# Rounds of eight tiles whose uses belong to the round ahead, in a two-layer graph attention kernel, with guard sums and finishing steps placed at other steps

### What does this kernel compute?

```python
scores = (Wh @ a1)[:, None] + (We @ a2)[None, :]
e = jnp.where(scores > 0, scores, ALPHA * scores)
e = jnp.where(adj > 0, e, NEG_BIG)
attention = jax.nn.softmax(e, axis=1)
entity_emb_weighted = attention @ entity_embs
h_prime = entity_emb_weighted + item_embs
return jax.nn.elu(h_prime)
...
x = _layernorm(x + _L0_gnn_ref(x, L0_gnn_entity_embs, adj, L0_gnn_W, L0_gnn_a), axis=-1)
x = _layernorm(x + _L1_gnn_ref(x, adj, L1_gnn_W, L1_gnn_a), axis=-1)
```

### Which lines change?

In the rounds of eight tiles, TensorE's order was: three fills, four uses of the round before, three fills, the counts, two fills, four uses of this round. It becomes two fills, four uses, three fills, four uses (all eight of the round before), three fills, the counts. Group 1 joins groups 0 and 7 in a list `LATE`: the guard sums for the next group stand at step 16 of group 1 instead of step 4, in a bank of their own, with the copy, the guard arithmetic and the spreads behind them at 20, 24 and 28. In group 7 these stand 4 steps earlier than before. The five banks are primed and their first five scores made before the guard arithmetic of group 0. The query products of the other groups go in pieces half as large. VectorE's three row sums of a finished group move from steps 2, 7, 12 to step 31 of the group before and steps 3, 7; the exponential of `exp_neg` moves from step 28 to 25 and `make_weights1` from 16 to 12; `keep_acc` from 4 to 5. The copies of the guard and denominator sums are numbered anew to fit.

```diff
--- before.py
+++ after.py
@@ -50,17 +50,20 @@
     TILES = (range(T), range(SPLIT), range(SPLIT, T))
 
 
-    TURN_AT, KEEP_ATTENDED_AT, KEEP_DEN_AT, TURN_DEN_AT, DEN_AT = 4, 8, 8, 8, 17
-    GUARD_SUMS_AT, KEEP_SUMS_AT, TURN_GUARD_AT = 16, 20, 20
-    GUARD_AT = (17, 24)
-    S_AT, KEEP_S_AT = (16, 24), (20, 28)
-    U_AT, KEEP_U_AT = (24, 28), (27, 31)
+    KEEP_ACC_AT = 5
+    TURN_AT, KEEP_ATTENDED_AT, KEEP_DEN_AT, TURN_DEN_AT = 4, 8, 8, 8
+    LATE = (0, 1, G - 1)
+    DEN_AT = {G - 1: 14}
+    GUARD_SUMS_AT, KEEP_SUMS_AT, TURN_GUARD_AT = {G - 1: 12}, {G - 1: 16}, {G - 1: 16}
+    GUARD_AT = {0: 24, 1: 24, G - 1: 20}
+    S_AT, KEEP_S_AT = {0: 24, 1: 24, G - 1: 20}, {0: 28, 1: 28, G - 1: 24}
+    U_AT, KEEP_U_AT = {0: 28, 1: 28}, {0: 31, 1: 31, G - 1: 28}
     SUM_AT = 4
-    OWN_ROWS_AT, OWN_AT = 15, 19
-    EXP_NEG_AT = 28
-    WEIGHTS_AT = 16
-    OTHERS_AT = (2, 5, 8, 11, 14, 17)
-    ROWS_AT, LAST_ROWS_AT = (2, 7, 12), (1, 5, 9)
+    OWN_ROWS_AT, OWN_AT = 11, 12
+    EXP_NEG_AT = 25
+    WEIGHTS_AT = 12
+    OTHERS_AT = (5, 7, 9, 11, 13, 15, 17, 19, 21)
+    ATTENDED_ROWS_AT, ROWS_AT = T - 1, (3, 7)
     LAST_ATTENDED_AT = 5
     LAST_AT, LAST_PACE = 9, 2
     LAST_EXP_NEG_AT, LAST_WEIGHTS_AT = 12, 20
@@ -260,7 +263,7 @@
         def guard_bank(m):
 
 
-            return acc[m % 2] if m in (1, FIRST, LAST) else sums
+            return acc[m % 2] if m - 1 in LATE or m == LAST else sums
 
         def row_bank(m):
 
@@ -268,23 +271,23 @@
 
         def guard_copy(m):
 
-            return m if m < FIRST else 9 if m == FIRST else 11
+            return m if m < 2 else 3 if m == 2 else m + 1 if m < FIRST else 10 if m == FIRST else 12
 
         def den_copy(m):
 
-            return m + 2 if m < G - 1 else (10, 12, 13)[m - G + 1]
+            return 2 if m == 0 else m + 3 if m < G - 1 else (11, 13, 14)[m - G + 1]
 
         def sums_out(c):
 
-            return score[0] if c == 13 else acc[(0, 1, 0, 1, 0, 1, 0, 1, 0, 0, 1, 1, 0)[c]]
+            return score[0] if c == 14 else acc[(0, 1, 0, 0, 1, 0, 1, 0, 1, 0, 0, 1, 1, 0)[c]]
 
         def rows_of(g):
 
             return 3 * g + (g > OWN_GROUP)
 
-        def due(pair, n):
-
-            return pair[n in (0, G - 1)]
+        def due(at, n, otherwise):
+
+            return at[n] if n in at else otherwise
 
         def by_tile(rows):
 
@@ -599,15 +602,15 @@
             keep_u(0)
             for k in range(STEPS):
                 n, jt = divmod(k, T)
-                if n > 0 and jt == TURN_AT:
+                if n > 0 and jt == KEEP_ACC_AT:
                     keep_acc(n - 1)
                 if n == G and jt == TURN_AT:
                     keep_sums(den=G - 1)
                 if n > 0 and jt == (KEEP_ATTENDED_AT if n < G else LAST_ATTENDED_AT):
                     keep_attended(n - 1)
                 if 0 < n < G and jt == KEEP_DEN_AT:
-                    keep_sums(guard=n + 1 if n < G - 1 else None, den=n - 1)
-                if n in (0, G - 1) and jt == KEEP_SUMS_AT:
+                    keep_sums(guard=None if n in LATE else n + 1, den=n - 1)
+                if n in LATE and jt == due(KEEP_SUMS_AT, n, 20):
                     keep_sums(guard=n + 1)
                 if n == 0 and jt == SUM_AT + QUADS:
                     keep_sum(0)
@@ -634,9 +637,9 @@
                         keep_attended(FIRST)
                     if jt == SPLIT + 5:
                         exp_parts()
-                if n < G and jt == due(KEEP_S_AT, n):
+                if n < G and jt == due(KEEP_S_AT, n, 20):
                     keep_s(n + 1)
-                if n < G and jt == due(KEEP_U_AT, n):
+                if n < G and jt == due(KEEP_U_AT, n, 27):
                     keep_u(n + 1)
                 exp_step(k)
             keep_acc(LAST)
@@ -669,7 +672,7 @@
 
             def other_queries():
 
-                room = few_products.shape[1]
+                room = few_products.shape[1] // 2
                 dve.wait_ge(nodes_in, 16)
                 for first in range(GT, T, room):
                     tiles = slice(first, min(first + room, T))
@@ -1033,13 +1036,16 @@
             dve.wait_ge(first_nodes_in, 16)
             mine(project(x[:, 0:GT, :], QUERIES, s_col[:, 0:GT], products[:, 0:GT, :]))
             offsets(0, slice(0, GT))
+            dve.wait_ge(primed, 1)
+            for k in range(BANKS):
+                score_step(k)
             dve.wait_ge(dve_step, steps[0])
             for _ in guard(0):
                 pass
-            dve.wait_ge(primed, 1)
             for k in range(STEPS):
                 n, jt = divmod(k, T)
-                score_step(k)
+                if k >= BANKS:
+                    score_step(k)
                 if k == 0:
                     others = other_queries()
                 if k in OTHERS_AT:
@@ -1047,16 +1053,17 @@
                 if jt == 0:
                     guards = guard(n + 1) if n < G else last_results()
                     dens_ahead = denominators(n - 1) if 0 < n < G else iter(())
-                rows_at = ROWS_AT if n < G else LAST_ROWS_AT
-                if n >= 2 and jt in rows_at:
-                    sum_rows(n - 2, rows_at.index(jt))
+                if n >= 2 and jt in ROWS_AT:
+                    sum_rows(n - 2, 1 + ROWS_AT.index(jt))
+                if 0 < n < G and jt == ATTENDED_ROWS_AT:
+                    sum_rows(n - 1, 0)
                 if n == OWN_GROUP + 2 and jt == OWN_ROWS_AT:
                     sum_rows(OWN_GROUP, 3)
-                if jt >= DEN_AT:
+                if jt >= due(DEN_AT, n, 17):
                     next(dens_ahead, None)
-                if n < G and jt >= due(GUARD_AT, n):
+                if n < G and jt >= due(GUARD_AT, n, 17):
                     next(guards, None)
-                    if n in (0, G - 1):
+                    if n in LATE:
 
                         next(guards, None)
                 if n == G - 1 and jt == OWN_AT:
@@ -1087,7 +1094,7 @@
                 if m == 1:
 
                     pe.wait_ge(sum_kept, 1)
-                elif m >= FIRST:
+                elif m - 1 in LATE or m == LAST:
 
                     pe.wait_ge(den_read, m - 1)
                 tiles = TILES[part]
@@ -1108,15 +1115,14 @@
             def turn_sums(c):
 
                 pe.wait_ge(sums_kept, c + 1)
-                if 2 <= c <= 8:
-
-                    pe.wait_ge(attended_made, c - 1)
-                if c in (guard_copy(FIRST), guard_copy(LAST)):
-
-                    pe.wait_ge(den_read, G - 1 if c == guard_copy(FIRST) else G)
-                if c in (den_copy(G - 1), den_copy(FIRST)):
-
-                    pe.wait_ge(attended_made, G if c == den_copy(G - 1) else FIRST + 1)
+                for m in range(FIRST + 1):
+                    if c == den_copy(m):
+
+                        pe.wait_ge(attended_made, m + 1)
+                for m in (2, FIRST, LAST):
+                    if c == guard_copy(m):
+
+                        pe.wait_ge(den_read, m - 1)
                 for t in range(GT):
                     last = pe.transpose(by_tile(sums_out(c)[:, :])[:, t, :], sums_sb[:, t, :], ident[:, :])
                 last.then_inc(sums_turned, 1)
@@ -1245,23 +1251,23 @@
 
             def beside(n, jt):
 
-                if n < G and jt == due(U_AT, n):
+                if n < G and jt == due(U_AT, n, 24):
                     spread_u(n + 1)
                 if n == 0 and jt == SUM_AT:
                     sum_over_partitions()
                 if 0 < n < G and jt == TURN_AT:
                     turn(n - 1)
-                    if n < G - 1:
+                    if n not in LATE:
                         guard_sums(n + 1)
                 if 0 < n < G and jt == TURN_DEN_AT:
                     turn_sums(den_copy(n - 1))
-                if n in (0, G - 1) and jt == GUARD_SUMS_AT:
+                if n in LATE and jt == due(GUARD_SUMS_AT, n, 16):
                     guard_sums(n + 1)
-                if n in (0, G - 1) and jt == TURN_GUARD_AT:
+                if n in LATE and jt == due(TURN_GUARD_AT, n, 20):
                     turn_sums(guard_copy(n + 1))
-                if n < G - 1 and jt == due(S_AT, n):
+                if n < G - 1 and jt == due(S_AT, n, 16):
                     spread_s(n + 1)
-                if n == G - 1 and jt == due(S_AT, n):
+                if n == G - 1 and jt == due(S_AT, n, 16):
                     spread_own_s()
 
             pe.wait_ge(weights_in, 16)
@@ -1288,26 +1294,26 @@
             pe.matmul(sums[:, 0:2], ones[0:2, :], end_diag[:, :], start=True, stop=True
                       ).then_inc(ends_spread, 1)
             pe.wait_ge(ends_kept, 2)
-            pe.matmul(sums[:, :], ones_b[:, :], u_rows[:, 1, :], start=True, stop=True)
-            guard_sums(0)
-            turn_sums(guard_copy(0))
-
             for i in range(BANKS):
                 last = pe.matmul(score[i][:, :], ones_b[:, :], u_rows[:, 1, :],
                                  start=True, stop=True)
```

(14 more changed lines are left out.)

### Where does the old version spend its time?

The page is one execution under the profiler, slowest core; times in us unless marked ns, Lnnn a source line. Parts: engine busy times, 40 slices in busy tenths (PEclk is TensorE's granted clock), DMA queues, the critical chain, the costliest instruction groups (busy, mean ns, idle before and its releaser), DMA issues.

```text
span 368.4 us, 5523 instructions; the slowest of 8 cores (365.4 to 368.4 us)
## 1 busy us (share of the span) xinstructions
PE 312.5 (85%) x1917; PEld 89.5 (24%) x1918; DVE 284.9 (77%) x533; ACT 209.6 (57%) x363; POOL 172.2 (47%) x248
## 2 busy tenths in 40 slices
PE   3231589994999999999999999999999999969790
PEld 2010222221222322322232222223223222212330
DVE  2750698671599799979979989996999799786625
ACT  0020346580667767677767767686778557645530
POOL 8850000020064665867577585747647565830001
PEclk9999959998799999999999999999999999989786
DMA  7999999999991998599499779900000000000000
GB/s 155 180 177 184 204 173 174 171 169 176 171 165 41 148 163 165 97 154 173 77 155 160 131 127 158 168 7 2 0 2 1 0 3 0 2 0 0 3 0 14
DMA packets 5995, 37.28 MB, mean 101 GB/s; under 512 B 720, under 2 KB 1104, under 8 KB 1744
## 3 DMA queue, kind: packets, MB, share of 16 engines
q0 software_dynamic: 4608, 33.56, 55.3%
q1 hardware_dynamic: 1360, 3.38, 3.5%
HBM read 70.35 MB, written 0.13 MB: 191 GB/s over the span
## 4 chain that ended last, share of the span: by engine, by line
PE 40%; DVE 26%; issue 14%; DMA 11%; POOL 5%; ACT 2%; another core or an unknown queue 1%; POOLq 0%; DVEq 0%; ACTq 0%
PE acc L1148 20%; DVE score L809 18%; DMA edges<-in_adj_dram 7%; PE sums L1161 7%; PE score L1130 6%; DMA x<-in_nodes_dram 4%; PE sums L1102 3%; ACT probs L521 1%; PE acc L1121 1%; DVE heights L771 1%; DVE u_wide L786 1%; DVE u_whole L778 1%; PE acc L1181 1%; DVE heights L767 1%
## 5 line engine op out<-in xcount | busy, mean ns | idle before, releaser
L809 DVE SCALAR_TENSOR_TENSOR score<-s_row,nd_col,edges 128x512 f32<-128x512 f32 x288 | 222.4, 817 | 32.7 <-ACT probs L521 31.0
L521 ACT ACTIVATE probs<-score,d_col 128x512 f32<-128x512 f32 x288 | 181.2, 689 | 92.2 <-PE score L1130 92.0
L1148 PE MATMUL acc<-probs,values 128*64 128x512 f32 x576 | 146.8, 632 | 0.0
L1161 PE MATMUL sums<-probs,den_ones 128*9 128x512 f32 x576 | 69.3, 594 | 0.0
L1130 PE MATMUL score<-u_rows,ones_b 32*128 32x512 bf16 x288 | 54.0, 396 | 11.9 <-DVE score L809 10.3
L1148 PEld LDWEIGHTS acc<-probs,values 128*64 128x64 f32 x576 | 36.2, 141 | 61.9 <-issue 48.5
L334 POOL DMA_DIRECT2D edges<-in_adj_dram x32 | 18.0, 571 | 51.7 <-DVE score L809 50.9
L1130 PEld LDWEIGHTS score<-u_rows,ones_b 32*128 32x128 bf16 x288 | 13.2, 91 | 94.9 <-DVE score L809 64.3
L1102 PE MATMUL sums<-edges,guard_weights 128*8 128x512 bf16 x224 | 15.9, 421 | 18.9 <-DMA edges<-in_adj_dram 16.2
L386 POOL TENSOR_TENSOR tmp_a<-value_sum,dens 128x256 f32<-128x256 f32 x7 | 6.9, 990 | 40.8 <-DVE dens L837 26.9
L466 POOL TENSOR_TENSOR stats<-stats,half_neg 128x4 f32<-128x4 f32 x2 | 2.5, 1230 | 38.6 <-DVE stats L948 38.6
(11 more groups left out here) (190 smaller groups left out, 283.2 us busy)
## 6 DMA issues: line engine op xcount, KB each, us to landing
edges<-in_adj_dram POOLq DMA_DIRECT2D x32, 1024.0 KB, 27.1
values<-in_entities_dram SPq DMA_DIRECT2D x1, 1024.0 KB, 8.0
nodes_T_sb<-in_nodes_T_dram SPq DMA_DIRECT2D x8, 128.0 KB, 9.4
x<-in_nodes_dram SPq DMA_DIRECT2D x1, 896.0 KB, 14.2
x<-in_nodes_dram SPq DMA_DIRECT2D x1, 128.0 KB, 18.4
out_dram<-values SPq DMA_DIRECT2D x1, 128.0 KB, 1.7
w_sb<-n_weights_of_layers_dram SPq DMA_DIRECT2D x1, 98.0 KB, 2.4
```

Of the source, the lines that this page charges most:

```text
L521: nc.scalar.activation(probs[:, k % PROBS, :], score[k % BANKS][:, :], ACT.Exp, bias=d_col[:, layer_of(n), jt:jt + 1], scale=BIG).then_inc ...
L809: dve.scalar_tensor_tensor(out=score[k % BANKS][:, :], in0=s_row[:, n % 2, :], scalar=nd8_col[:, layer_of(n), jt:jt + 1], in1=edges[:, edg ...
L1148: ins = pe.matmul(acc[m % 2][h:h + HALF, :], values[layer_of(n)][:, jt, :], probs[:, k % PROBS, :], start=k < first_step(m) + 2, stop=k >= ...
L1161: last = pe.matmul(sums[q * QUAD:q * QUAD + WINDOWS + 1, :], den_ones[:, :], probs[:, (b * QUADS + q) % PROBS, :], start=b * QUADS == firs ...
```

### How long did it take before?

| | |
|---|---|
| time, median of 3 runs | 369.9 us (369.83 to 370.83) |
| time of the profiled execution | 370.2 us |
| its span, slowest core (core 6) | 368.4 us (all cores 365.4 to 368.4) |
| TensorE matmul busy | 312.5 us, 85% |
| VectorE busy | 284.9 us, 77% |
| ScalarE busy | 209.6 us, 57% |
| GpSimd busy | 172.2 us, 47% |
| chain that ended last | TensorE 40%, VectorE 26%, issue 14%, DMA 11% |

### What did the forecast say?

TensorE was taken to bound the middle groups, busy 31.04 of 31.4 us. Gains of 7.1, 2, 0.5 and 0.3 us less 1.8 us made 8.1 us, so 361.8 us, range 357.5 to 366.5 us.

### Did it help?

Change in run time: +3.8%.

The kernel became slower: 384.2 us (383.5 to 384.3) against 369.9 us, a ratio of 1.038 (95% interval 1.036 to 1.040). The forecast was 361.8 us.

What follows compares the result with a forecast made beforehand.

Steps and rivals of the forecast that it cites:

- The new round has the same cyclic order and gains 2 us in all: TensorE's round: no work removed, but two tiles more from fill to use gain 0.3 us a group, 2 us in all.
- The earlier row sums cost 0.3 us in each of six groups: VectorE's row sums: squares wanted at step 3, some 1.3 us before they can be ready; 1.8 us charged in all.
- The end gains 0.3 us by finishing earlier: End of the kernel: earlier finishing gains perhaps 0.3 us.
- The wait in group 1 goes, 7.1 us: Group 1: moved guard sums spare TensorE the 5.44 us wait for group 2's mask and slow uses, 7.1 us.
- The earlier start brings 0.5 us: Group 0: starting earlier gains only an estimated 0.5 us, as group 1's mask comes by the same full queue.
- The rival named in the prediction: VectorE's waits for GpSimd, 1.3 us at two sums in six groups, reach TensorE in full: 375.6 us; slower given 0.03.

### Why was the prediction wrong?

It forecast 361.8 us and the kernel took 384.2 us.

The main cause of the slowdown: steps on ScalarE and VectorE that wait for TensorE or GpSimd stand too early in their engines' order, ahead of scores and exponentials that were ready. With the new round kept and these steps moved behind what the round lets in, the kernel took 368.3 us against 372.2 us of the kernel before on the same chip, 0.990 instead of 1.038. With all steps as in the changed kernel and TensorE's old round alone put back, two runs took 374.5 and 377.2 us against 372.8 us, 1.005 and 1.012: most of the loss needs the new round together with the steps that did not follow it. The ratios 0.990 and 1.038, each against the kernel before on its own chip, differ by 4.8%, about 17.7 us of 369.9 us.

**The new round has the same cyclic order and gains 2 us in all.** This step failed. The cyclic order is the same, and with the steps following it groups 5 and 6 take 31.43 us against 31.6 us before, 0.2 us less on average where 0.3 us was forecast. But the work beside the round (spreads, transposes, guard sums) kept its place against the uses while the fills moved two tiles ahead. The old round put its spread at step 24 behind the fills up to tile 26, and ScalarE's copy stood ahead of exponential 27: a fit. In the new round fills up to tile 28 come first, and exponentials 27 and 28 stand behind a copy ahead of which ScalarE idles 2.07 us. VectorE then waits 1.21 us for a bank, 0.20 us before. Moving only the copies one or two steps later took 0.9 to 1.0 us off each of groups 2 to 6 and brought the ratio to 1.023. I had read TensorE's order and not the orders of the two engines that meet it. Nor did the round bring its 2 us once the steps followed. Where the bound's row is spread at step 28 (groups 0 and 1, and group 7 with the later steps) it costs 0.68 us of its own, as TensorE has by then filled the group's last tile and waits for the copy. That kernel, whose row sums still came earlier than before, took 368.3 us; with the late guard sums and the new start, but the old round and the old row sums, the kernel took 366.9 us. The Trainium skill says on its page "Trainium Architecture — The Big Picture", section "Inside one NeuronCore", that each engine has its own instruction stream and that they synchronize only through semaphores; the trace agrees, since ScalarE idles 2.07 us although tiles were filled.

**The earlier row sums cost 0.3 us in each of six groups.** The mechanism was right and the term was mis-sized. VectorE was to want the squares 1.3 us too early, and its sum waits 1.19 us for GpSimd in the changed kernel and 1.53 us with the old round alone put back; what was wrong is the share of that which reaches TensorE. Freed early, GpSimd then stood 2.43 us ahead of its load, which waits for the slot's last score, so the squares came no sooner. With the old round but the new steps, groups 2 to 4 take 32.87 us where they take 31.4 to 31.5 us with the old row sums, exponential, weights and copy of the accumulator put back as well: 1.3 to 1.5 us each, and 0.3 us in groups 5 and 6, where GpSimd has no loads left to issue and this wait is absent. In the changed kernel, two steps more for the row sums gave 0.8 us in each of groups 2 to 4. The idle time of VectorE over a group (2.9 us) did not absorb it: the wait falls where TensorE takes each score as soon as it is there, and TensorE waited 1.03 us.

**The end gains 0.3 us by finishing earlier.** This step failed most in size. The stretch behind group 7 came out 0.3 us shorter on the slowest core, by luck, as on five others it grew by 0.6 to 1.0 us; but group 7, whose earlier steps were charged with nothing, lost 8.4 us (33.6 to 42.0 us; 6.5 us by the median over the cores), the largest single loss. Its guard arithmetic was put at step 20, where VectorE stood 4.23 us for transposes, with no scores made ahead; the copy of the own query row stood 3.85 us; the own queries' sum, moved from step 15 to 11, waited 1.74 us for GpSimd with TensorE stopping 1.58 us behind it, where before it had waited 1.82 us and TensorE 0.36 us; and the clock fell to 0.57 and 0.65 behind such gaps. Putting back its steps alone gave 38.8 us and putting back the old round alone 39.7 us (37.7 and 38.1 us by the medians over the cores). Both together, with the old row sums, exponential, weights and copy of the accumulator too, gave 33.6 us, and later steps in the new round 33.1 to 33.8 us. The two causes overlap: the early steps are early in either round, and the steps of before are early in the new one.

**The wait in group 1 goes, 7.1 us.** This step held. Late guard sums and the new start alone took 366.9 us against 372.2 us (0.986), and group 1 8.3 us less. In the changed kernel group 1 shows 5.15 us of it; with the old round put back it takes another 2.8 us less (32.20 us), so what it lacks went to the steps that did not follow the round.

**The earlier start brings 0.5 us.** It brought nothing. The first fills came at 43.49 us instead of 42.80 us, behind a first mask that ended its wait at 37.14 us instead of 36.64 us. The mask of group 1, ready without a wait before on this core, was then waited for, 1.09 us in the changed kernel and 2.23 us with only the new start and the late guard sums of group 1. That the full queue would hold it was foreseen; even the rest was not there. The 2.7 us that the stretch up to group 1 lost came later: the counts behind the guard sums of group 1 start at 65.45 us against 65.58 us before, and after them TensorE waits 1.03 and 0.49 us for scores and 0.68 us for the copy of the bound's row.

**The rival named in the prediction** was that waits for GpSimd at two sums in six groups reach TensorE in full, 375.6 us. It had the right side and a true wait, but sums two steps later gave back only 0.8 us of the 2.1 us that each of groups 2 to 4 lost, and nothing in group 7; the copies and the guard arithmetic, which wait for TensorE, are not in it.

What stays open: how much of the last step in group 7 is the guard arithmetic, how much the copies and the last group's copy at step 4 instead of 5; they were moved together. Groups 2 to 4 keep 0.85 us over groups 5 and 6 with the row sums at 5 and 9; sums at still later steps were not tried in the new round. With the row sums two steps later alone, group 7 took 2.0 us more by the median over the cores; no run separates why.

### What carries over to other kernels?

When the order of work on one engine is shifted, list every instruction of the other engines that waits for it and ask which tiles will be ready by then; a copy must stand behind all of those, not behind those of the old order. Idle time of an engine over a whole round is no reserve where a neighbour takes each result at once. And a change of many constants is best made in parts: here one part was worth 1.4% and lay hidden under 5%.

### What did the runs show of the hardware?

A wait does not lengthen the instruction that waits: the copy of the bound's row is 0.59 us long whether 2.07 or 0.91 us of idle time stand ahead of it. The Trainium skill says on its page "Perfetto Trace Analysis", section "DVE / Act Engine Instruction (TENSOR_ADD, Activation, etc)", that the reported start is when the instruction begins to execute, the semaphores being satisfied before. The trace agrees.

Repeated gaps on TensorE of 1.34, 0.60 and 0.68 us (busy 1.78 us of the 4.40 us from 304.0 us in group 7) were followed by a granted clock of 0.57 over the next 3.1 us, that is, mostly at 1.2 instead of 2.4 GHz: the 16 matmuls of the counts took 3.21 us there and 1.91 us elsewhere. The gap of 1.03 us in each of groups 2 to 4 left the clock at 1.00. I had not charged for this.

The same gap need not have the same end. Earlier in group 7 four cores had a gap of 1.57 or 1.58 us; behind it the clock fell on two of them (0.88 on average from 286 to 300 us) and not on the other two (1.00). The two took 42.0 us for the group, the other six cores 39.8 to 40.3 us.
